# Whole token rows scattered into expert slots, and another order of work where stages meet

**Profile.** How to read it: one execution, slowest core, us unless ns; L and a number is a source line. 1 busy time by engine, 2 the same in 40 slices (tenths; PEclk the granted TensorE clock), 3 DMA queues, 4 the chain that set the end, 5 groups by cost and what they waited for, 6 DMA issues and landing times.

```text
span 1519.1 us, 24401 instructions
## 1 busy us (share of the span) xinstructions
PE 1302.1 (86%) x8578; PEld 1053.1 (69%) x8578; DVE 1033.2 (68%) x2679; ACT 694.6 (46%) x2023; POOL 527.2 (35%) x558
## 2 busy tenths in 40 slices
PE   0775599999999999999996699999999469999885
PEld 0664477777777777777774577777777358888774
DVE  8985578887878887788875488878887423333332
ACT  1993266665555656656653423333233113333332
POOL 2992211111101111111101014555557535665653
PEclk9998799999999999999997799999999779999998
DMA  4363444433334444443336023373322036767772
GB/s 150 74 126 75 111 112 119 112 102 101 102 106 125 126 125 116 121 125 111 97 92 193 28 98 112 112 277 112 111 93 75 28 121 216 226 216 227 218 186 34
DMA packets 95993, 190.34 MB, mean 125 GB/s; under 512 B 21455, under 2 KB 38415, under 8 KB 94976
## 3 DMA queue, kind: packets, MB, share of 16 engines
q1 hardware_dynamic: 69152, 145.18, 31.5%
q0 software_dynamic: 22640, 35.22, 9.3%
q10 hardware_dynamic: 4080, 8.39, 1.7%
HBM read 104.73 MB, written 44.21 MB: 98 GB/s over the span
## 4 chain that ended last, share of the span: by engine, by line
PE 41%; issue 15%; DVE 12%; POOL 10%; ACT 10%; DMA 10%; SPq 0%; POOLq 0%; DVEq 0%; ACTq 0%
PE pj L737 14%; PE pj L748 6%; POOL slot_table L978 5%; DMA out_h<-y,tokens 4%; DMA xg<-xn_dram,tokens 4%; PE pta L805 3%; DVE p L642 2%; ACT turned L148 2%; ACT scaled L147 2%; PE pg L1004 2%; DVE tl L582 2%; PE pu L1004 2%; POOL out_h L1417 2%; PE s L789 2%; PE ptb L805 2%
## 5 line engine op out<-in xcount | busy, mean ns | idle before, releaser
L472 POOL DMA_DIRECT2D stack<-tl x128 | 63.5, 502 | 349.5 <-DVE tl L582 346.4
L737 PE MATMUL pj<-wh_qkv,xh 128*128 128x512 f32 x384 | 159.9, 416 | 13.7 <-DVE tl L582 9.2
L737 PE MATMUL pj<-wh_qkv,xl 128*128 128x512 f32 x384 | 151.3, 394 | 0.0
L737 PE MATMUL pj<-wl_qkv,xh 128*128 128x512 f32 x384 | 150.5, 392 | 0.0
L978 POOL DMA_INDIRECT slot_table<-tw,slots x128 | 129.3, 1010 | 45.6 <-issue 38.9
L642 DVE TENSOR_SCALAR p<-p,rden 128x128 f32<-128x128 f32 (+1 forms) x512 | 135.6, 318 | 6.8
L1532 DVE COPY xTe<-px 128x320 f32<-128x320 f32 x64 | 28.4, 486 | 163.4 <-PE px L1450 163.4
L503 ACT ACTIVATE p<-s,nbias 128x128 f32<-128x128 f32 x256 | 90.4, 369 | 100.0 <-DVE nbias L632 100.0
L1417 POOL DMA_INDIRECT out_h<-y,tokens x64 | 91.5, 1430 | 105.1 <-DMA out_h<-y,tokens 54.6
L326 PE MATMUL psk<-q,cw 64*64 64x128 f32 x1024 | 67.4, 284 | 70.1 <-DVE q L279 67.9
L326 PEld LDWEIGHTS psk<-q,cw 64*64 64x64 f32 x1024 | 60.6, 139 | 76.7 <-POOLq L311 46.4
(11 more groups left out here) (226 smaller groups left out, 3730.3 us busy)
## 6 DMA issues: line engine op xcount, KB each, us to landing
stack<-th SPq DMA_DIRECT2D x248, 128.0 KB, 3.8
stack<-tl POOLq DMA_DIRECT2D x128, 128.0 KB, 3.8
wg<-in_gate SPq DMA_DIRECT2D x32, 512.0 KB, 4.1
wu<-in_up SPq DMA_DIRECT2D x32, 512.0 KB, 5.3
wd<-in_down SPq DMA_DIRECT2D x32, 512.0 KB, 4.7
h_dram<-kout SPq DMA_DIRECT2D x64, 128.0 KB, 3.1
hres<-h_dram SPq DMA_DIRECT2D x16, 512.0 KB, 4.7
h_dram<-hres SPq DMA_DIRECT2D x16, 512.0 KB, 2.8
```

The source lines that it names most:

```text
L472: g.dma_start(stack[t.other][part * DH:(part + 1) * DH, k, h].bitcast(F32), tl[h * DH:(h + 1) * DH, k].bitcast(F32)).then_inc(low_stacked, 16)
L737: last = mm(dst, a, b, start=(m == 0), stop=(m == len(parts) - 1))
```

**Old kernel.**

| what | value |
|---|---|
| time, median of 3 (lowest to highest) | 1525.19 us (1522.55 to 1526.97) |
| the profiled execution's own time | 1520.9 us |
| its span | 1519.1 us |
| TensorE clock granted, mean | 0.952 |
| PE busy | 1302.1 us (86%) |
| DVE busy | 1033.2 us (68%) |
| ACT busy | 694.6 us (46%) |
| POOL busy | 527.2 us (35%) |
| DMA moved | 190.34 MB, mean 125 GB/s |

**Reference program.**

```python
h = tok(x)                                  # (16, 256, 512)
h = h + attn(layernorm(h), wq, wk, wv, wo)  # rope, causal softmax, 16 heads
x = layernorm(h).reshape(T, d)              # T = 4096, d = 512
topk_idx, topk_w = router(x, router_w, e_bias)       # 4 of 32 experts, out of 3 of 8 groups
pos = arange(T * K) - group_start[e_sorted]          # place within the expert
valid = pos < C                                      # C = 160, further tokens are dropped
slots_token[dest], slots_w[dest] = token, weight     # E * C = 5120 slots
Xp = x[slots_token].reshape(E, C, d)
G, U = einsum(Xp, W_gate), einsum(Xp, W_up)          # d 512 -> 256
Y = einsum(silu(G) * U, W_down)                      # 256 -> 512
out = zeros((T, d)).at[slots_token].add(Y * slots_w[:, None])
h = h + out + (silu(x @ shared_gate.T) * (x @ shared_up.T)) @ shared_down.T
```

**Change tried.** Three things are changed. (1) Each normalised row of 512 numbers gets 16 more columns (token number, its four experts, its four weights, padding), 2112 bytes in all, and is scattered as a whole into `slot_rows`, once per chosen expert. The expert stage reads an expert's 160 slots with one plain load on SP's queue, and VectorE picks the weight out of the columns. `xn_dram`, the table and the gathers are gone; `slot_rows` is filled with an empty row beforehand, an eighth of it in each of the first eight sequences of attention. (2) Row buffers of the feed-forward stage are three instead of one; expert weight buffers are three instead of four, and expert rows and results have four each. (3) The order of work is another at the joints: the last stores of the state space are split over two queues; in the first sequence of attention the value projection and a row statistic come later and the fills of the stacks earlier; at the end of attention the first block's transposes, logits and gate products come after the output projection instead of before; in the last block all routing is done before the last two hidden parts.

```diff
-R = 4
+R, RY, RX = 3, 4, 3
+XTOK, XEXP, XWT, XW = D, D + 1, D + 5, D + 16
...
+    def store(eng, i, h2):
+        for a in range(NHI):
+            p0 = h2 * 64 + a * NB
+            dst = h_dram.rearrange("(c j e) d -> e c j d", c=NB, e=2)[h2, :, js(i), a * LO:(a + 1) * LO]
+            eng.dma_start(dst, kout[p0:p0 + NB, i % 2, :, :]).then_inc(h_written[i % 2], 16)
...
-            if i == NCHUNK - 1:
+            if i == NCHUNK - 2:
                 wait_rows(sp, NCHUNK // 2)
                 attn.sp_first_rows(sp, 0)
             sp.wait_ge(kout_ready, (i + 1) * NSLOT)
-            for h2 in range(2):
-                for a in range(NHI):
-                    p0 = h2 * 64 + a * NB
-                    dst = h_dram.rearrange("(c j e) d -> e c j d", c=NB, e=2)[
-                        h2, :, js(i), a * LO:(a + 1) * LO]
-                    sp.dma_start(dst, kout[p0:p0 + NB, i % 2, :, :]).then_inc(h_written[i % 2], 16)
+            for h2 in range(2 if i < NCHUNK - 1 else 1):
+                store(sp, i, h2)
...
+        act.wait_ge(kout_ready, NSTEP)
+        store(act, NCHUNK - 1, 1)
         attn.act_first(act)
...
-    FIRST_USES = ["xT0", "q0", "k0", "v0", "xT1", "q1", "k1", "qTa", "qTb", "v1", "kTa", "kTb"]
+    FIRST_USES = ["xT0", "q0", "k0", "v0", "xT1", "q1", "k1", "qTa", "qTb", "kTa", "kTb", "v1"]
...
-            if t.projects and not t.first:
-                fill(sp, t, 1)
+            if t.projects:
+                fill(sp, t, 1, (2,) if t.first else None)
+            if t.b in range(8):
+                ffn.sp_clear(sp, t.b)
...
-                deviate(t.b + 2)
+                if not t.first:
+                    deviate(t.b + 2)
...
+            if t.first:
+                deviate(1)
+                ffn.pool_bare(pool)
...
-        fill(act, t, 1)
+        fill(act, t, 1, (0,))
+        copy(act, t, "v1", vv[:, t.other, 1], None)
...
-        ffn.dve_between(dve)
         for u in range(2):
             add(NB - 1, u, LAST)
+        ffn.dve_after(dve)
...
-        ffn.pe_between(pe, 0)
         weigh(NB * NG - 1, NG - 1, 1)
-        ffn.pe_between(pe, 1)
         for u in range(2):
             pe.wait_ge(pj_free[u], LAST)
+            ffn.free_bank(pe, u)
             out_proj(NB - 1, u)
+        ffn.pe_after(pe)
...
+    def load_x(sp, n):
+        sp.dma_start(xn[n % RX][:, :, 0:D], block_of(hrows, n)).then_inc(x_in[n % RX], 16)
+
+    def pool_bare(pool):
+        nc.gpsimd.memset(bare[:, 0:D], 0.0).then_inc(bare_set, 1)
+        nc.gpsimd.memset(bare[:, XTOK:XTOK + 1].bitcast(I32), FAR).then_inc(bare_set, 1)
+        nc.gpsimd.memset(bare[:, XEXP:XW], 0.0).then_inc(bare_set, 1)
+
+    def sp_clear(sp, k):
+        sp.wait_ge(bare_set, 3)
+        sp.dma_start(slot_rows.rearrange("(k c p) d -> p k c d", p=P, c=CLEARED)[:, k],
+                     bare[:].unsqueeze(1).to_broadcast([P, CLEARED, XW])).then_inc(rows_cleared, 16)
...
-        sp.wait_ge(xn_ready, TQ)
-        sp.dma_start(block_of(xrows, 0), xn[:]).then_inc(xn_stored, 16)
...
+        for n in range(1, RX):
+            load_x(sp, n)
         for n in range(NBLK):
             sp.wait_ge(out_stored, n * 16)
             sp.dma_start(hres[:], block_of(hrows, n)).then_inc(hres_in, 16)
-            if n + 1 < NBLK:
-                sp.wait_ge(xn_ready, (n + 1) * TQ + TQ)
-                sp.dma_start(block_of(xrows, n + 1), xn[:]).then_inc(xn_stored, 16)
+            if n and n + 2 < NBLK:
+                sp.wait_ge(slots_out[(n - 1) % 2], ((n - 1) // 2 + 1) * PER_BLOCK_OUT)
+                load_x(sp, n + 2)
             for u in range(2):
                 sp.wait_ge(ys_free[u], n * 2 + 2)
             sp.dma_start(block_of(rows, n), hres[:]).then_inc(out_stored, 16)
-            if n == 2:
+            if n == 1:
...
+            if n == 0:
+                pool.wait_ge(rows_cleared, 8 * 16)
+            pool.wait_ge(tok_set, n + 1 + min(n + 1, RX))
+            pool.wait_ge(wt_ready, n + 1)
             pool.wait_ge(slots_ready, n + 1)
-            for k in range(TOPK):
-                g.tensor_copy(tw[:, :, k, 0], tok[:, n * TQ:n * TQ + TQ]).then_inc(pool_set, 1)
-            pool.wait_ge(pool_set, 6 + TOPK * (n + 1))
-
-            pool.wait_ge(empty_out, 16)
             for q in range(TQ):
                 for k in range(TOPK):
                     g.indirect_dma_start(
-                        table[:, :], bass.IndirectOffsetOnAxis(slots[:, q, k:k + 1].bitcast(U32), 0),
-                        tw[:, q, k, :], None, bounds_check=NE * CAP - 1, oob_is_err=False).then_inc(slots_out, 16)
+                        slot_rows[:, :], bass.IndirectOffsetOnAxis(slots[:, n % 2, q, k:k + 1].bitcast(U32), 0),
+                        xn[n % RX][:, q, :], None, bounds_check=NE * CAP - 1, oob_is_err=False).then_inc(slots_out[n % 2], 16)
+
+        def name_tokens(n):
+            if n >= RX:
+                pool.wait_ge(x_in[n % RX], n // RX * 16 + 16)
+            g.tensor_copy(xn[n % RX][:, :, XTOK].bitcast(I32), tok[:, n * TQ:n * TQ + TQ]).then_inc(tok_set, 1)
+            if n < RX:
+                g.memset(xn[n][:, :, XWT + TOPK:XW], 0.0).then_inc(tok_set, 1)
...
-        if (g, k) == (2, 1):
+        if (g, k) == (3, 1):
             turn_x(pe, 0, (0, 1))
-        if (g, k) == (3, 0):
-            turn_x(pe, 0, (2, 3))
-
-    def pe_between(pe, k):
-        if k == 0:
-            logits(pe, 0)
-        gate_or_up(pe, 0, 0, k)
-        if k:
-            scores(pe, 0)
-            for u in range(2):
-                pe.wait_ge(tp_free[u], 3)
+
+    def free_bank(pe, u):
+        pe.wait_ge(tp_free[u], 1)
+
+    def pe_after(pe):
+        turn_x(pe, 0, (2, 3))
+        logits(pe, 0)
+        for k in range(2):
+            gate_or_up(pe, 0, 0, k)
+        scores(pe, 0)
...
         if g == 1:
-            statistics(dve, 0)
-            normalise(dve, 0)
             dve.wait_ge(rwh_done, 1)
             v.tensor_tensor(rwl[:], rw[:], rwh[:].bitcast(F32), ALU.subtract).then_inc(w_split, 1)
+            statistics(dve, 0)
         if g == 2:
+            normalise(dve, 0)
+        if g == 3:
             lower_x(dve, 0, (0, 1))
-        if g == 3:
...
             if not more:
                 keep_groups()
-                pick_expert(0)
+                for k in range(TOPK):
+                    pick_expert(n, k)
+                weigh(n)
             hidden(n, 2)
             if more:
                 normalise(dve, n + 1)
                 keep_groups()
-                pick_expert(0)
-            else:
-                pick_expert(1)
+                pick_expert(n, 0)
             lower_h(n, 2)
+            if not more:
+                give_slots(n)
...
+    def load_rows(sp, e):
+        if e >= RY:
+            sp.wait_ge(y_added[e % RY], (e // RY - 1) * 32 + 32)
+        sp.dma_start(xg[:, e % RY], slot_view[:, e]).then_inc(x_loaded[e % RY], 16)
...
-        sp.wait_ge(stage.ffn.slots_out, stage.ffn.all_slots)
-        sp.dma_start(tab[:], table.rearrange("(g s) c -> g s c", s=HALF)).then_inc(tab_loaded, 16)
+        for u in range(2):
+            sp.wait_ge(stage.ffn.py_full[u], NBLK * 2)
+        for u in range(2):
+            sp.wait_ge(stage.ffn.slots_out[u], stage.ffn.all_slots)
+        for e in range(RY):
+            load_rows(sp, e)
         for e in range(R, NE):
             load(sp, e)
+            if e + 1 >= RY and e + 1 < NE:
+                load_rows(sp, e + 1)
...
-        def gather(e):
-            k = e % R
-            if e >= R:
-                pool.wait_ge(x_full, e - R + 1)
-            for h in range(2):
-                g.indirect_dma_start(xg[:, k, h, :], None, xn_dram[:, :],
-                                     bass.IndirectOffsetOnAxis(tokens[:, 2 * e + h:2 * e + h + 1].bitcast(U32), 0),
-                                     bounds_check=T - 1, oob_is_err=False).then_inc(x_loaded[k], 16)
-
         def add(e):
-            k = e % R
+            k = e % RY
             if e:
-                pool.wait_ge(y_added[(e - 1) % R], (e - 1) // R * 32 + 32)
+                pool.wait_ge(y_added[(e - 1) % RY], (e - 1) // RY * 32 + 32)
             pool.wait_ge(y_ready, e + 1)
             for h in range(2):
-                g.indirect_dma_start(out[:, :], bass.IndirectOffsetOnAxis(tokens[:, 2 * e + h:2 * e + h + 1].bitcast(U32), 0),
+                g.indirect_dma_start(out[:, :], bass.IndirectOffsetOnAxis(xg[:, k, h, XTOK:XTOK + 1].bitcast(U32), 0),
                                      y[:, k, h, :], None, bounds_check=T - 1, oob_is_err=False,
                                      compute_op=ALU.add).then_inc(y_added[k], 16)
 
-        pool.wait_ge(cleared, 1)
-        pool.wait_ge(stage.ffn.xn_stored, NBLK * 16)
-        pool.wait_ge(tab_ready, 2)
-        for e in range(R):
...
+        def weights(e):
+            k = e % RY
+            dve.wait_ge(x_loaded[k], e // RY * 16 + 16)
+            dve.wait_ge(y_ready, max(e - RY + 1, 0))
```

(69 more changed lines are left out.)

142 lines of the change are left out of this document (61 added, 81 removed).

**Effect.** Change in run time: -1.1%.

| | before | after |
|---|---|---|
| median | 1524.44 us (4 runs, 1522.55 to 1526.97) | 1509.29 us (4 runs, 1502.54 to 1510.08) |
| ratio | 1 | 0.989, 95% interval 0.9857 to 0.9922 |
| span of the profiled execution | 1519.1 us | 1508.3 us |
| PE busy | 1302.1 us | 1303.1 us |
| POOL busy | 527.2 us | 446.4 us |

The account below looks back on a forecast made before the run. TensorE was taken as nearly always busy in attention and feed-forward, GpSimd's queue as holding back the expert stage. 1525 - 16 - 8 - 6 - 2 - 2 + 4 = 1495 us, range 1473 to 1516 us.

Parts of the forecast that it names:

- The expert stage: Largest term: plain loads on SP's queue take the gathers out of GpSimd's; serial adds stay; 16 of 24 us less.
- Everything ahead of the experts: The terms before the expert stage together: 8, 6, 2 and 2 us less, 4 us more for clearing.
- Into attention: Joint into attention: filling the key stack before the second sequence's statistic saves about 6 us.
- Clearing the slot rows beside attention: Attention: clearing 21.6 MB competes with the stack fills, 4 us more over the eight sequences.
- The joint behind attention: After attention: shorter VectorE work ahead of the last softmaxes against overlap lost after them, 2 us less.
- The feed-forward blocks: Feed-forward blocks: TensorE nearly always busy, so little to win inside; 2 us less.
- The joint to the experts: Before the first expert transpose: only scatters and one plain load remain, last routing ends earlier; about 8 us less.
- The fear that rows of 2112 bytes would slow the scatters: Joint to the experts: scatters moving 2112 bytes a row instead of 8 eat some of the 8 us gain.
- The rival: Clears stall each next sequence's scores 4 us (32 us), expert stage keeps its old pace: about 1535 us; slower had chance 0.08.

**Why the prediction was right, and where it was not.**

The forecast was 1495 us with 1473 to 1516 us; 1509.3 us lies inside, and faster was right. But the forecast gain was 30 us and the measured one is 15, and the largest term had the wrong sign. The kernel is faster because the stages ahead of the experts end 24.3 us sooner (first expert transpose at 1202.47 instead of 1226.75 us); it is not faster by more because the expert stage takes 305.8 us instead of 292.4.

**The expert stage: forecast 16 us less, measured 13.5 us more. This step failed.** It said that plain loads on SyncE's queue take the gathers out of the way of the serial output adds, and that only the adds' own chain would remain. It named the new wait (a row load waits for the adds of four experts earlier) and gave it 8 of 24 us. It overlooked what stands behind that row load in SyncE's in-order list (SP in the profile): the weights of an expert, 1.5 MB. SyncE stood 207.6 us for adds and then issued rows and weights together with the next pair of adds. The adds landed in 6.2 us instead of 4.0, TensorE waited 20.7 us for rows and 6.4 us for up weights (before: 22.0 us for rows, none for weights), and the mean step from one expert's adds to the next was 8.80 us, before 8.41 us, where TensorE needs 7.69 us. With the token column copied aside, so that nothing on that queue waits for adds, the stage fell from 305.8 to 271.0 us and the kernel took 1472.7 us. With only the weights' wait for the adds put back into that kernel the stage was 294.4 us and the kernel 1496.6 us, and TensorE waited 19.3 us for up weights. These two runs show the cause: waits for the output adds on the queue that carries the rows and the weights. The fourth weight buffer given back changed the stage by 1.6 us, and the freed kernel does without it, so its loss is not the reason. The forecast for the removal of the gathers was sound in itself; the freed kernel wins 21.4 us on the stage of before. How the 34.8 us divide between the row's wait and the weights behind it is known only in one order of removal (23.4 us for the weights, 11.4 us left): the run with the rows' wait kept and the weights freed had to issue the rows on GpSimd's queue, which put 0.88 us of issue between the serial adds. TensorE then waited 45.2 us for rows and the kernel took 1534.2 us, so that run does not settle it.

**Everything ahead of the experts: forecast 14 us less, measured 24.3 us less. Right in sign, too small.** This is where the whole gain comes from. One by one, by the positions of the same events in both traces:

- Into attention, forecast 6 us less by filling the stacks before the statistic. Measured 3.0 us, and not by that: with the old order of this first sequence the first scores came at 175.8 us, as early as with the new one (177.3), and before the change at 180.3 us. What came earlier is the end of the state space: its last result is copied out at 126.97 us instead of 137.57. Before, VectorE took the first rows' statistic ahead of the last chunk's combination, and stood 11.6 us until their load had landed at 128.03 us; TensorE's last products came behind that. Now these rows are loaded one chunk earlier, and VectorE stands 0.9 us for them. That this is the cause was read, not isolated by a run. Most of the 10 us was given back before the first scores.
- Clearing the slot rows beside attention, forecast 4 us more. The 21.6 MB of that sum were wrong, it is 10.8 MB (8 DMAs of 1320 KB). Measured no cost: from the first scores to the same step of the last but one sequence it takes 596.4 us before and 596.5 us after. The 9.21 us that one fill took beside the shared weights did not carry over.
- The joint behind attention, forecast 2 us less, measured 3.9 us: the lead grows from 2.9 us in the last sequence but one to 6.8 us at the first block's second gate product. Between them the lead was down to 0.1 us, at the first scores of the last sequence (811.5 us in both); the load of the shared weights took 11.53 us there instead of 9.1.
- The feed-forward blocks, forecast 2 us less, measured 7.4 us: the first block lost 2.85 us and the six behind it won 10.22 us. Before, TensorE stood 1.3 us at the end of a block (8.0 us in six such waits), because a chain through GpSimd came late: scatters, output sum, ScalarE's copy, the logits' copy, and only then the counts. The chain at the last of them, before:

```profile
1153.36 0.97 POOL slot_table L978
...
1154.34 1.32 POOL hres L998
...
1155.68 0.60 ACT ys L1166
1156.28 0.48 ACT lgT L1121
...
1156.93 0.25 PE tp L1073 x4
...
1157.70 4.54 PE pg L1004 x12
```

  The next products then took 4.54 us for 12, against 2.72 us for the 12 after them: the granted clock was 0.60 of full speed from 1157.7 to 1162 us, so for most of these products it was at the lower of its two levels (1.2 GHz, not 2.4); from 1162 us on it was 1.00. Before it fell TensorE had stood 1.33 us, up to 1156.93. This followed three of the six standings and made two of the blocks take 41.9 and 41.8 us; behind the other three the clock stayed at 1.00 and a block took 40.0 to 40.2 us. So the standing alone does not explain it. After the change both are gone: these blocks take 38.9 to 39.1 us, and the same 12 products took 2.94 us. The old wait of VectorE for the scatters is not the reason: put back, it left the time at 1507.8 us. Whether GpSimd's lighter work or that of the queues is, no run isolated.
- The joint to the experts, forecast 8 us less, measured 10.1 us. From the last scatter's DMA to the first expert transpose it takes 6.0 us instead of 10.4, since the table's load, its transposition and the gather are gone. Routing the last block earlier is worth about 2.5 us, as the run with the old order there showed; another 1.6 us is the clock above, and 1.6 us lie between the slots and the last scatter (23.9 us before, 22.3 us after). The fear that rows of 2112 bytes would slow the scatters was unfounded: the issue of one took a median of 977 ns before and after.

So the range held in part by luck: two errors partly cancelled, a gain forecast 10 us too small ahead of the experts and one forecast 29.5 us too large in the expert stage.

**The rival** (clears stall attention by 32 us, and loads that wait for old adds keep the expert stage at its old pace, 1535 us) had the right mechanism in its second half, and was too mild there: the stage did not keep its pace, it got 13.5 us longer. Its first half did not happen.

**What to carry to other kernels.**

When a load is given a new thing to wait for, look at what stands behind it in the same engine's list: it all gets the same wait, and it all leaves at the same moment as whatever the awaited transfer also releases. Free a buffer by its last cheap reader (here 80 x 2 token numbers copied aside) and not by the slowest one. At a joint, compare the same events of two traces; a stage's gain can be paid back in the next one, and the total hides both.

**What the runs showed that I had not expected.**

- The median issue of a scatter by index was 977 ns with 8 bytes a row and with 2112 bytes a row.
- A plain load issued by GpSimd between two serial adds lengthened the step from landing to the next issue from 0.76 to 1.64 us.
- With the freed row buffers TensorE was busy for all of 218 us at full clock in the expert stage, although the output adds were still serial and landed in 5.0 us.
- The clears moved 10.8 MB (8 DMAs of 1320 KB, landing in a median of 6.8 us) beside attention. From its first scores to the last sequence but one it took 596.5 us with them and 596.4 us without.
- Kernels with the same expert code had expert stages of 304.9 to 314.3 us in their profiles, while 1502.5 to 1510.1 us was the spread of the changed kernel's own times.
